# Score passes in 64-row halves of the array, and TensorE's other work in batches

## The edit

Slots of eight steps become phases of four. The six products of parts, two class rows and three maxima rows fit in 53 rows, so a stack now holds heads 0 to 3 of a half-unit in rows 0 to 63 and heads 4 to 7 in rows 64 to 127; in a phase the second pass works in one half and the first pass, five phases ahead, in the other. Masks become matmuls of 64 rows on 64-column tiles. All bench tasks and the values pass follow in one batch after the four heads. There are three stack buffers, loaded earlier and by two transfers per half-unit, and five idle units. ScalarE and VectorE work off a phase's four exponentials or maxima before the bench tasks.

```diff
+    G = 64
+    QD = HH // 2
+    MROW = CLS + 2
     KA = MROW
     KB = MROW + 3
     NM = NT * HH + 2
+    NSMALL = 10
+    NA, NB = 3, 2
...
+    NBUF = 3
+    NIDLE = 5
+    OFF = B + NIDLE
+    UNITS = ([(SELF, b) for b in range(B)] + [(CROSS, b) for b in range(B)] + [(IDLE, 0)] * NIDLE
              + [(CLASS, b) for b in range(B)])
     SPLIT_ON_POOL = (CLASS,)
-    CROSS0, CLASS0, NU = B, 2 * B + 2, len(UNITS)
+    CROSS0, CLASS0, NU = B, 2 * B + NIDLE, len(UNITS)
...
+    LEAD = 5
+    FIRST, LAST = -12, 4 * NU + 6
+    PHASES = range(FIRST, LAST)
...
+    bench_at = {b: [] for b in PHASES}
+    for g in live_halves:
+        bench_at[2 * g - 3].append(("max_rows", g))
+    for g in live_halves:
+        bench_at[2 * g + 3].append(("turn_out", g))
+    for u in live_units:
+        bench_at[4 * u + 6].append(("turn_heads", u))
+        bench_at[4 * u + 8].append(("project", u))
+    for u in live_units:
+        bench_at[4 * u - 2].append(("values", u))
+    for g in live_halves:
+        if kind(g // 2) == CLASS:
+            bench_at[2 * g + 2].append(("reg_turn", g))
+            bench_at[2 * g].append(("reg_scores", g))
+    for u in live_units:
+        if u == CROSS0:
+            bench_at[4 * u - 10].append(("turn_bias", 0))
+        if kind(u) in (SELF, CROSS):
+            bench_at[4 * u - 10].append(("turn_x", u))
+        if kind(u) == CROSS:
+            bench_at[4 * u - 10].append(("turn_ctx", u))
+        if kind(u) in (SELF, CROSS):
+            bench_at[4 * u - 9].append(("qk", u))
+    for u in live_units:
+        if kind(u) == CROSS:
+            bench_at[4 * u + 11].append(("turn_x3", u))
+            bench_at[4 * u + (14 if u < LAST_CROSS else 12)].append(("q_tokens", u))
+            bench_at[4 * u + (13 if u < LAST_CROSS else 14)].append(("qk3", u))
+    bench_at[TURN_CLASS].append(("turn_class", 0))
+    for g in live_halves:
+        if kind(g // 2) == CLASS:
+            bench_at[2 * g + 1].append(("reg_values", g))
...
+    def lead_half(b):
+        g = (b + LEAD) // 2
+        return g if g in chunk_base else None
+    def max_part(b, j):
+        c = max_chunks(lead_half(b))
+        n = 3 if kind(lead_half(b) // 2) == SELF else 4
+        i = n * ((b + LEAD) % 2) + j
+        return [(i, c[i])] if j < n else []
...
+    def stacks_at(b):
+        t = []
+        for g in live_halves:
+            u = g // 2
+            first = kind(u) == CLASS and u < CLASS0 + NBUF
+            if b == (4 * LAST_CROSS + 8 if first else 4 * u - 7 + g % 2 if kind(u) != CLASS else 2 * g - 8):
+                t.append(g)
+        return t
...
-        stk = sb("stk", [P, 2, NH, 2, S], BF16)
-        qx = sb("qx", [P, 2, NH, 32], BF16)
-        qx_cls = sb("qx_cls", [1, 2, 2, NH, 32], BF16)
+        stk = sb("stk", [P, NBUF, 2, QD, 2, S], BF16)
+        qx = sb("qx", [P, NBUF, 2, QD, 2, 32], BF16)
+        qm = sb("qm", [P, NBUF, 2, QD, 2, 32], BF16)
...
             def second_pass(g, c):
-                u, buf, h = g // 2, (g // 2) % 2, HH * (g % 2) + c
+                u, buf, r, j = g // 2, (g // 2) % NBUF, c // QD, c % QD
                 i = HH * half_no[g] + c
+                rows = slice(G * r, G * r + KB)
                 if c == 0:
                     pe.wait_ge(max_ready[g % 2], max_count(g))
-                if i >= 2:
-                    pe.wait_ge(exp_done, i - 1)
+                if i >= NB:
+                    pe.wait_ge(exp_done, i - NB + 1)
                 at = 0
                 for t, a, b in SPANS[kind(u)]:
-                    last = pe.matmul(ps_b[:, i % 2, at:at + b - a], stk[0:KB, buf, h, 1, t * P:(t + 1) * P],
-                                     stk[0:KB, buf, h, 0, a:b], start=True, stop=True)
+                    last = pe.matmul(ps_b[:, i % NB, at:at + b - a], stk[rows, buf, g % 2, j, 1, t * P:(t + 1) * P],
+                                     stk[rows, buf, g % 2, j, 0, a:b], start=True, stop=True)
                     at += b - a
                 last.then_inc(scores, 1)
             def first_pass(g, i, chunk):
                 what, h1 = chunk
-                u, buf, h0 = g // 2, (g // 2) % 2, HH * (g % 2)
+                u, buf, r = g // 2, (g // 2) % NBUF, h1 // QD
+                rows = slice(G * r, G * r + KA)
                 no = chunk_base[g] + i
                 if i == 0:
                     pe.wait_ge(stack_sem(g), stack_count(g))
-                if what == "reg":
-                    pe.wait_ge(qx_ready, class_no(g) + 1)
-                if no >= 3:
-                    pe.wait_ge(max_taken, no - 2)
-                bank = ps_a[:, no % 3, :]
+                if no >= NA:
+                    pe.wait_ge(max_taken, no - NA + 1)
+                bank = ps_a[:, no % NA, :]
                 def part(dst, h, t, a, b, start):
-                    return pe.matmul(dst, stk[0:KA, buf, h, 0, t * P:(t + 1) * P], stk[0:KA, buf, h, 1, a:b],
+                    return pe.matmul(dst, stk[rows, buf, g % 2, h % QD, 0, t * P:(t + 1) * P],
+                                     stk[rows, buf, g % 2, h % QD, 1, a:b],
                                      start=start, stop=True, skip_group_check=True)
+                half = slice(G * r, G * r + G)
+                def mask(at, step, n, e, t):
+                    v = bank[:, at:at + step * (n - 1) + G] if n == 1 else bank.rearrange(
+                        "p (a k) -> p a k", k=step)[:, 0:n, at:at + G]
+                    m = pick[half, 4 * P + G * t:4 * P + G * (t + 1)]
+                    pe.matmul(v, pick[half, P * e:P * (e + 1)], m if n == 1 else m.unsqueeze(1).broadcast_to([G, n, G]),
+                              start=first[0], stop=False, skip_group_check=True)
+                    first[0] = False
+                first = [True]
                 if what == "tile0":
-                    pe.matmul(bank, identb[:, :], mask_c[:, :, :].rearrange("p a b -> p (a b)"),
-                              start=True, stop=False, skip_group_check=True)
+                    mask(0, P, 4, 0, 0)
+                    mask(G, P, 4, 1, 0)
                     for j in range(4):
-                        last = part(bank[:, P * j:P * (j + 1)], h0 + h1 + j, 0, 0, P, False)
+                        last = part(bank[:, P * j:P * (j + 1)], h1 + j, 0, 0, P, False)
                 elif what == "tile1":
-                    pe.matmul(bank.rearrange("p (a b) -> p a b", a=2)[:, :, P:S], identb[:, :], mask_c[:, 0:2, :],
-                              start=True, stop=False, skip_group_check=True)
+                    mask(P, S, 2, 0, 0)
+                    mask(P + G, S, 2, 1, 0)
                     for j in range(2):
-                        last = part(bank[:, S * j:S * (j + 1)], h0 + h1 + j, 1, 0, S, False)
+                        last = part(bank[:, S * j:S * (j + 1)], h1 + j, 1, 0, S, False)
                 elif what == "window":
-                    pe.matmul(bank[:, 0:2 * WW], identb[:, :], mask_w[:, :, :].rearrange("p a b -> p (a b)"),
-                              start=True, stop=False, skip_group_check=True)
+                    mask(2 * G, 0, 1, 1, 0)
+                    mask(G, S, 2, 0, 0)
+                    mask(WW, 0, 1, 2, 1)
+                    mask(0, S, 2, 3, 1)
                     for t in range(NT):
                         a = t * (S - WW)
-                        last = part(bank[:, WW * t:WW * (t + 1)], h0 + h1, t, a, a + WW, False)
+                        last = part(bank[:, WW * t:WW * (t + 1)], h1, t, a, a + WW, False)
                 elif what == "full":
                     for t in range(NT):
-                        last = part(bank[:, S * t:S * (t + 1)], h0 + h1, t, 0, S, True)
+                        last = part(bank[:, S * t:S * (t + 1)], h1, t, 0, S, True)
                 else:
-                    for j in range(4):
-                        for q in range(2):
-                            last = pe.matmul(bank[32 * j:32 * j + 32, S * q:S * (q + 1)],
-                                             qx[0:KA, buf, h0 + 4 * q + j, :], stk[0:KA, buf, h0 + 4 * q + j, 1, :],
+                    for q in range(2):
+                        for j in range(QD):
+                            last = pe.matmul(bank[32 * j:32 * j + 32, S * q:S * (q + 1)], qx[:, buf, g % 2, j, q, :],
+                                             stk[:, buf, g % 2, j, 1, :],
                                              start=True, stop=True, skip_group_check=True)
                 last.then_inc(max_scores, 1)
...
-            for g in SLOTS:
-                for p in range(8):
+            pe.wait_ge(consts_made, 1)
+            pe.wait_ge(pick_in, 16)
+            for b in PHASES:
+                g, h = b // 2, b % 2
+                for j in range(QD):
                     if g in half_no:
-                        second_pass(g, p)
-                    if g + 2 in chunk_base:
-                        for i, chunk in max_part(g + 2, p):
-                            first_pass(g + 2, i, chunk)
```

(191 more changed lines are left out.)

280 lines of the change are left out of this document (129 added, 151 removed).

## The program it belongs to

```python
def attn(x):            # self: causal, B x 256 tokens, 16 heads of 8
    q, k, v = (split_heads(lora_linear(x, w, a, b)) for ...)
    scores = where(causal, q @ k.T / sqrt(8), -inf)
    return lora_linear(softmax(scores) @ v, wo, ao, bo)
def xattn(x, ctx):      # cross: keys and values from ctx, |i - j| <= 64
    scores = where(local_mask, (x @ Wq + bq) @ (ctx @ Wk + bk).T / sqrt(8), -inf)
    return (softmax(scores) @ (ctx @ Wv + bv)) @ Wo + bo
def ffn(x):             # classed attention; the first 5 tokens are registers
    q, k, v = x @ W_qkv
    sim = mean over heads of cos(q[5:], g_info[0, 0]);  sim scaled to 0..1 over all batches
    pos = sim > 0.9
    # a token attends to the registers and to the tokens of its own class;
    # a register's output is the mean of attending to either class
    return out @ W_proj + b_proj
x = x + attn(layernorm(x)); x = x + xattn(layernorm(x), ctx); x = x + ffn(layernorm(x))
```

## Where the time went without the edit

| | us |
|---|---|
| median of 3 (lowest, highest) | 532.7 (529.59, 534.08) |
| span of the profiled execution | 529.1 |
| PE / PEld busy | 433.9 / 296.0 |
| DVE / ACT / POOL busy | 377.0 / 290.0 / 172.4 |

### One profiled run, no edit

One profiled execution on the slowest core, in us unless ns is written; L12 is line 12 of the kernel. 1 busy time (PEld: TensorE's weight loads), 2 busy tenths in 40 slices (PEclk: granted clock), 3 DMA queues, 4 the chain that ended last, 5 costly groups with the idle time before them and its releaser, 6 DMA issues.

```text
span 529.1 us, 13604 instructions
## 1 busy us (share of the span) xinstructions
PE 433.9 (82%) x4921; PEld 296.0 (56%) x4921; DVE 377.0 (71%) x971; ACT 290.0 (55%) x659; POOL 172.4 (33%) x331
## 2 busy tenths in 40 slices
PE   5367989998998888888888886525499998999996
PEld 3145656665665656666656664311266665766653
DVE  3366788777786798898898884376367776877842
ACT  2104756766665647656665565320166665766773
POOL 8702364223332454564555456210101010010100
PEclk9988999999999999999999999755669999999998
DMA  3584335442453334553455421502113231323100
GB/s 104 157 170 115 68 91 123 105 115 61 96 124 93 67 91 99 127 140 98 105 135 128 93 62 35 120 0 64 34 39 65 48 76 37 78 45 77 38 24 13
DMA packets 56278, 44.41 MB, mean 84 GB/s; under 512 B 10018, under 2 KB 53396, under 8 KB 53908
## 3 DMA queue, kind: packets, MB, share of 16 engines
q1 hardware_dynamic: 56212, 43.54, 35.7%
HBM read 22.96 MB, written 20.55 MB: 82 GB/s over the span
## 4 chain that ended last, share of the span: by engine, by line
PE 42%; DMA 19%; issue 12%; DVE 11%; POOL 8%; ACT 5%; SPq 3%; ACTq 0%; POOLq 0%; DVEq 0%
PE ps_v L612 9%; DMA stk<-part_scr 8%; PE ps_b L547 8%; PE ps_a L566 7%; POOL pr L1099 6%; DMA stk<-cls_scr 5%; DMA max_scr<-mt 4%; DVE nm L896 3%; PE bench L667 2%; PE bench L700 2%; ACT pr L838 2%; PE bench L668 2%; PE bench L639 1%; SPq L459 1%; PE ps_a L580 1%
## 5 line engine op out<-in xcount | busy, mean ns | idle before, releaser
L896 DVE TENSOR_REDUCE nm<-ps_a 128x2 f32<-128x512 f32 (+2 forms) x368 | 222.2, 637 | 59.5 <-PE ps_a L566 58.4
L838 ACT ACTIVATE pr<-ps_b 128x384 f32<-128x384 f32 (+1 forms) x384 | 196.2, 528 | 79.3 <-PE ps_b L547 75.9
L566 PE MATMUL ps_a<-stk 96*128 96x256 bf16 (+2 forms) x768 | 135.0, 267 | 8.1 <-DMA stk<-cls_scr 8.0
L547 PE MATMUL ps_b<-stk 99*128 99x256 bf16 (+2 forms) x768 | 134.8, 259 | 4.8 <-ACT pr L838 4.4
L612 PE MATMUL ps_v<-pr,vv 128*32 128x256 f32 (+2 forms) x1536 | 89.5, 351 | 8.6 <-POOL pr L1099 7.9
L566 PEld LDWEIGHTS ps_a<-stk 96*128 96x128 bf16 x768 | 73.7, 102 | 34.3 <-DMA stk<-cls_scr 12.1
L1099 POOL TENSOR_SCALAR_AFFINE_SELECT pr<-pr 128x256 f32<-128x256 f32 (+1 forms) x128 | 65.0, 538 | 50.0 <-ACT pr L838 49.9
L547 PEld LDWEIGHTS ps_b<-stk 99*128 99x128 bf16 x768 | 64.1, 99 | 26.5 <-ACT pr L838 11.7
L612 PEld LDWEIGHTS ps_v<-pr,vv 128*32 128x32 f32 x1536 | 41.5, 110 | 37.7 <-POOL pr L1099 11.5
L1093 POOL TENSOR_SCALAR_AFFINE_SELECT pr<-pr 128x1024 f32<-128x1024 f32 x32 | 35.1, 1098 | 83.8 <-ACT pr L838 83.8
L777 ACT ACTIVATE mt<-bench 48x128 bf16<-48x128 bf16 (+1 forms) x48 | 12.9, 269 | 65.0 <-PE bench L639 64.9
(11 more groups left out here) (141 smaller groups left out, 537.6 us busy)
## 6 DMA issues: line engine op xcount, KB each, us to landing
stk<-part_scr SPq DMA_DIRECT2D x48, 384.0 KB
part_scr<-parts SPq DMA_DIRECT2D x48, 192.0 KB, 3.1
part_scr<-parts SPq DMA_DIRECT2D x48, 128.0 KB, 2.4
part_scr<-parts SPq DMA_DIRECT2D x48, 64.0 KB, 2.0
stk<-max_scr SPq DMA_DIRECT2D x96, 6.0 KB
out_dram<-xr SPq DMA_DIRECT2D x8, 128.0 KB, 3.7
xr<-in_x_dram SPq DMA_DIRECT2D x1, 896.0 KB, 5.7
max_scr<-mt SPq DMA_DIRECT2D x32, 12.0 KB
```

The source lines that it names most:

```text
L547: last = pe.matmul(ps_b[:, i % 2, at:at + b - a], stk[0:KB, buf, h, 1, t * P:(t + 1) * P], stk[0:KB, buf, h, 0, a:b], start=True, stop=True)
L566: return pe.matmul(dst, stk[0:KA, buf, h, 0, t * P:(t + 1) * P], stk[0:KA, buf, h, 1, a:b], start=start, stop=True, skip_group_check=True)
L838: act.activation(pr[:, i % RING, 0:wd], ps_b[:, i % 2, 0:wd], ACT.Exp, scale=SCALE).then_inc(exp_done, 1)
L896: dve.tensor_reduce(dst, src, AX.X, ALU.max, negate=True).then_inc(max_taken, 1)
```

## Measured

The edit cost 7.9% of the run time.

The changed kernel takes 574.7 us (median of 4, 569.5 to 579.0) where the kernel before takes 531.8 us (median of 4): ratio 1.079, 95% interval 1.072 to 1.087. The profiled execution has a span of 573.7 us against 529.1.

What follows compares the result with a forecast made beforehand. The prediction took TensorE as first limit and VectorE as second where the change acts. Gains of 11 us in self-attention, 5 in cross-attention and 3 in classed attention gave 532.7 - 19 = 514 us, range 486 to 548.

Steps and rivals of the forecast that it cites:

- in the classed stage overlap gains little: Classed stage: the fourth second pass waits 1.6 us for exponentials, about the serial passes' time; 140 us lose 2%, 3 us.
- way to the other side: Batched tasks share two late-cleared banks; TensorE idles 0.3 us in each of about 96 phases; some 548 us; slower 0.34.
- Overlap itself: Score passes in opposite row halves can overlap; full overlap would save 0.9 us of each four classed heads.
- Self-attention: About 140 us of self-attention lose 8%, 11 us; overlapping passes and mask matmuls save some 0.3 us a phase.
- Cross-attention: 125 us of cross-attention lose 4%, 5 us, since VectorE is close; some 0.3 us a phase expected.
- The set-up and the class-forming middle stay: Set-up before self-attention and middle before the classed stage: both keep their time, adding nothing to the sum.
- The third stack buffer: Stack loads: a third buffer removes TensorE's waits for them, such as 9.2 us before the causal mask.

## Afterwards

### Why the prediction was wrong

The forecast was 514 us, 3.5% faster, by a sum of 11 us gained in self-attention, 5 in cross-attention, 3 in the classed stage, and nothing elsewhere. The kernel became 7.9% slower (574.7 us).

- **Main cause: gathering TensorE's other work in one batch behind the four heads, above all in the classed stage.** With bench tasks and values pass put back between the heads in that stage alone (and, to suit, the copy of `ps_v` two heads earlier, whose share was not measured by itself), the kernel took 542.1 us, 2.4% above before instead of 7.9%. The classed stage, 138.1 us before and 153.6 in the changed kernel, then took 122.1 us. With the batch undone everywhere the kernel took 538.0 us by the median, 0.5% above before by the ratio. In the batched classed stage TensorE could issue two heads and then stood, 0.46 us in one phase of its timeline, for a bank of `ps_b`. These waits for exponentials came to 20.9 us in the stage, and to 1.3 us without its batch. So at the full clock the two score passes of four heads took 2.13 us a phase with the batch, no less than before the change one after the other (2.07), and 1.50 us with other work between them.
- **The step that failed: "in the classed stage overlap gains little", 3 us, counted the passes and not the phase.** The forecast set the wait before the fourth second pass, 1.6 us (1.56 measured), against 1.84 us for serial passes. For the passes it came out about right: 2.13 us against 2.07, though it left out the copy of `ps_v` (0.59 us), which stands between the first and second exponential of every second phase and makes its passes last 2.38 us where the others last 1.89. But the sum left the other work as it was, and in a batch that took 2.54 us a phase where it had taken 2.24 between the heads. The added 0.30 us is the size of the forecast's way to the other side, bench banks cleared late: 0.3 us a phase. That was given as a rival, at 548 us for the whole kernel, and not put in the sum. In the classed stage weight loads waited 13.2 us for such banks, at most 1.3 before; that these waits are the 0.30 us is read from the trace, not from a run. Together the phase took 0.37 us more at the full clock, some 11.5 us of the 15.5 lost; the other 4 go with the lower clock (0.89 against 0.96).
- **Overlap itself was right.** With both passes in the same half of the rows the kernel took 612.2 us (597.8 to 616.6), 4% to 7% more than the changed one. With the batch undone the classed stage is 12 to 17 us shorter than before the change (121.4 to 126.1 us in three kernels), where 3 were forecast; no run takes the overlap alone out of such a kernel. The Trainium skill, "TensorEngine Tiling (Array Packing)", Performance Considerations, says under PSUM Bottleneck that tiling speeds TensorE but not the emptying of PSUM, which may become the limit after a fourfold speedup. The trace shows such waits, 33.6 us in all for ScalarE to empty `ps_b`, but also that the order decides: with the same tiling and no batches they were 1.5 us.
- **Self-attention was right in direction**: -2.3 us where 11 were forecast. Phases wholly at 2.4 GHz took 3.82 us on average against 4.17 before, 8% less, as forecast. One phase of 10.7 us, with a 3.9 us wait for a load of queries and keys and 6.8 us at 1.2 GHz from then on, gave back most of the rest. Here the batch did no harm: with it undone phases at the full clock took 4.18 us, and the stage 134.4 us against 134.2.
- **Cross-attention: the clock, which the forecast did not price.** The stage grew by 8.6 us where 5 were to be won (of 125 us; the trace has 152.9). Phases wholly at 2.4 GHz were shorter (4.23 us against 4.93, and 4.25 with the batch undone), but the stage's mean clock was 0.86, 45 us at 1.2 GHz; it was 1.00 before. Across the runs with batches kept, undone, and undone with the transfers moved, the stage took 161.5, 146.5 and 141.4 us at clocks of 0.86, 0.95 and 0.99, so each us at the lower level went with about 0.5 us more: (161.5 - 141.4) / (45 - 3). That is a comparison of traces; a run that held the clock there without added cost was not made. Ahead of falls at 190, 211 and 231 us TensorE had stood 1.3 us each time for VectorE to free a bank of maxima, a wait that the forecast did not name, and elsewhere up to 1.8 us for VectorE to clear a bench bank, the kind that it named as its way to 548 us.
- **"The set-up and the class-forming middle stay" was wrong by 18 us.** The middle grew by 10.9 us: 5.1 until the classes are transposed, 3.8 from there to the first score matmul that needs them, 2.0 from there to the first classed phase. The 3.8 us have their cause in the order of transfers: the store of the classes stood on the one queue behind parts of a unit needed much later. With those moved (and the class rows loaded in smaller groups) in the kernel without batches, that stretch took 4.7 us instead of 8.8. The rest stays open. Of the set-up's 7.6 us only the trace tells, not a run: the first maxima were stored 6.4 us later, behind small loads on the same queue. The chain of waits, changed and then before:

```profile
42.72 3.24 DMA max_scr<-mt
```

```profile
36.36 1.37 DMA max_scr<-mt
```

- **The tail's 4.3 us** go with the clock: 0.60 there against 0.83 before.
- **The third stack buffer removed less than forecast**: waits for loads of queries and keys fell from 14.1 us (9.2 and 4.9, two kinds of mask and pass) to 10.6 in four waits, one of 5.8 us in the set-up, where no third buffer helps, and one of 3.9 us in self-attention. In the classed stage the six waits for class rows, 6.0 us, are gone.

### What to carry to other kernels

When an engine is made faster, ask what its consumer now does: with two banks between TensorE and ScalarE, it was other TensorE work between the producers that hid the 0.6 us exponentials of the classed stage, and gathering that work in a batch turned them into waits. In self-attention, whose exponentials are shorter, the batch did no harm, so ask it of each stage. Overlap by row halves and interleaving are not at odds: putting the other work back between overlapped pairs gave the shortest classed stage of all runs. Price the stages that a change is said to leave alone too: when a schedule is rewritten, the order on a single transfer queue moves with it.

### What the hardware showed that was not expected

- Going to and from 64-row work did not eat up the gain: with tasks between the heads, so with several such changes a phase, a classed phase at the full clock took 3.93 us against 4.67 with one batch. The Trainium skill, "TensorEngine Tiling (Array Packing)", Key Properties, says that a change of tiling mode drains TensorE; the trace shows about 0.2 us of issue time ahead of such a change, and no run here isolates the drain.
- The granted clock fell in cross-attention at much the same busy share of PE: 135.9 of 161.5 us (84%) at a mean of 0.86, and 129.6 of 152.9 us (85%) at 1.00 before. Busy time as the profile counts it did not tell which kernel would keep its clock.
